# New timetable for the side work of a fused cross-attention, attention and expert block, and stack loads of 48 rows

## What was changed

Three things. The loads of a stack become 4 transfers of 48 rows in place of 12 of 16 rows; for that the parts lie in memory in the order of the stack's rows, with the part that occurs twice stored twice, and a store takes one part, so that the high part goes out before the low one is made. The tables are new: the work of the next batch is issued about 6 half-steps earlier, the stores and stack loads 4 to 7 earlier too (stack 3 stays), the projection to v moves from 36 half-steps before the batch's start to its first half-steps, also for batch 0, where it leaves the lead; the output projection of batches 0 and 1 moves 15 half-steps later and that of batch 2 stays. A few semaphore counts change with them, which are left out here.

```diff
-    qk_dram = nc.dram_tensor("qk_dram", (4, 2, P, S), fp32, kind="Internal").ap()
+    qk_dram = nc.dram_tensor("qk_dram", (4, H // 2, 3, DH, S), fp32, kind="Internal").ap()
...
+        def stacks_filled(g, b):
+
+            return (b * 4 + (0 if g else 8)) * 16 if b else 0
...
-        BLOCKS = {-92: ("cT", 0, 0), -90: ("cT", 1, 0), -89: ("xT", 0, 0), -88: ("xT", 1, 0), -82: ("gv", 0, 0),
-                  -81: ("V", 0, 0), -80: ("V", 0, 1), -78: ("Q", 0, 0), -77: ("Q", 0, 1), -76: ("V", 1, 0), -74: ("V", 1, 1), -73: ("Q", 1, 0), -72: ("Q", 1, 1),
-                  -68: ("Y", 0, 0), -66: ("Y", 0, 1), -65: ("Y", 1, 0), -64: ("Y", 1, 1), -50: ("sT", 0, 0), -49: ("sT", 1, 0),
-                  -46: ("q", 0, 0), -45: ("q", 0, 1), -44: ("q", 1, 0), -42: ("q", 1, 1), -41: ("k", 0, 0), -40: ("k", 0, 1), -38: ("k", 1, 0), -37: ("k", 1, 1),
-                  -36: ("v", 0, 0), -34: ("v", 0, 1), -33: ("v", 1, 0), -32: ("v", 1, 1), 72: ("O", 0, 0), 74: ("O", 0, 1), 75: ("O", 1, 0), 76: ("O", 1, 1)}
...
-        VECTOR = {-103: (("x", 0),), -101: (("x", 1),), -100: (("x", 2),), -98: (("x", 3), ("x", TT)),
-                  -93: (("scale", 0),), -92: (("scale", 1),), -91: (("scale", 2), ("scale", 3)), -88: (("cT", 0),), -86: (("cT", 1),), -81: (("gv", 0),),
-                  -79: (("V", 0),), -76: (("Q", 0),), -73: (("V", 1),), -71: (("Q", 1),), -65: (("Y", 0),), -64: (("x1", 0),), -62: (("x1", 1),),
-                  -63: (("Y", 1),), -61: (("x1", 2),), -60: (("x1", 3), ("x1", TT)), -56: (("src", 0), ("src", 1)), -54: (("src", 2), ("src", 3)),
-                  -43: (("q", 0),), -40: (("q", 1),), -38: (("k", 0),), -35: (("k", 1),), -33: (("v", 0),), -31: (("v", 1),),
-                  75: (("O", 0),), 76: (("r", 0),), 77: (("O", 1),), 78: (("r", 1),), 79: (("r", 2),), 80: (("r", 3), ("r", TT)),
-                  81: (("dot", 0),), 83: (("dot", 1),), 86: (("dot", 2),), 96: (("dot", 3),), 111: (("xn", 0), ("xn", 1)), 113: (("xn", 2), ("xn", 3))}
-        VECTOR.update({16 * g + 18 + i: ((part, g),) for g in range(G) for i, part in ((0, "av"), (1, "rec")) + (((4, "aT"),) if g % 2 else ())})
-        QUEUE = {-117: ("load", 0), -42: ("store", 0), -39: ("store", 1), -37: ("store", 2), -36: ("stack", (0, "q")), -34: ("store", 3),
-                 -31: ("stack", (0, "k")), -22: ("stack", (1,)), -6: ("stack", (2,)), 2: ("stack", (3,))}
+        BLOCKS = {-98: ("cT", 0, 0), -96: ("cT", 1, 0), -95: ("xT", 0, 0), -93: ("xT", 1, 0), -92: ("V", 0, 0), -90: ("V", 0, 1), -88: ("gv", 0, 0),
+                  -86: ("Q", 0, 0), -84: ("Q", 0, 1), -82: ("V", 1, 0), -81: ("V", 1, 1), -79: ("Q", 1, 0), -78: ("Q", 1, 1),
+                  -74: ("Y", 0, 0), -72: ("Y", 0, 1), -70: ("Y", 1, 0), -68: ("Y", 1, 1), -56: ("sT", 0, 0), -55: ("sT", 1, 0),
+                  -52: ("q", 0, 0), -51: ("q", 0, 1), -50: ("q", 1, 0), -48: ("q", 1, 1), -47: ("k", 0, 0), -46: ("k", 0, 1), -44: ("k", 1, 0), -43: ("k", 1, 1),
+                  -2: ("v", 0, 0), 0: ("v", 0, 1), 3: ("v", 1, 0), 5: ("v", 1, 1)}
...
+        VECTOR = {-109: (("x", 0),), -107: (("x", 1),), -106: (("x", 2),), -104: (("x", 3), ("x", TT)),
+                  -99: (("scale", 0),), -98: (("scale", 1),), -97: (("scale", 2), ("scale", 3)), -94: (("cT", 0),), -92: (("cT", 1),), -87: (("gv", 0),),
+                  -86: (("V", 0),), -83: (("Q", 0),), -79: (("V", 1),), -76: (("Q", 1),), -71: (("Y", 0),), -70: (("x1", 0),), -69: (("x1", 1),),
+                  -67: (("Y", 1),), -66: (("x1", 2),), -65: (("x1", 3), ("x1", TT)), -61: (("src", 0), ("src", 1)), -60: (("src", 2), ("src", 3)),
+                  -49: (("q", 0),), -46: (("q", 1),), -44: (("k", 0),), -41: (("k", 1),), 1: (("v", 0),), 6: (("v", 1),)}
+        for g in range(G):
+            VECTOR.update({16 * g + 18 + i: ((part, g),) for i, part in ((0, "av"), (1, "rec")) + (((4, "aT"),) if g % 2 else ())})
+        QUEUE = {-116: ("load", 0), -49: ("store", (0, 0)), -48: ("store", (0, 1)), -46: ("store", (1, 0)), -45: ("store", (1, 1)), -44: ("store", (2, 0)),
+                 -43: ("store", (2, 1)), -42: ("stack", (0, "q")), -41: ("store", (3, 0)), -39: ("store", (3, 1)),
+                 -36: ("stack", (0, "k")), -26: ("stack", (1,)), -13: ("stack", (2,)), 2: ("stack", (3,))}
         QUEUE.update({16 * g - 8: ("maxima", g) for g in range(G)})
-        GPSIMD = {-98: "ln0", -90: "bias", -59: "ln1", -53: "x1", -47: "residual", 80: "ln2", 113: "xf"}
+        GPSIMD = {-104: "ln0", -96: "bias", -64: "ln1", -58: "x1", -52: "residual"}
         GPSIMD.update({16 * g + 20: ("an", g) for g in range(G)})
+        OUT_BLOCKS = {87: ("O", 0, 0), 89: ("O", 0, 1), 91: ("O", 1, 0), 92: ("O", 1, 1)}
+        OUT_VECTOR = {90: (("O", 0),), 91: (("r", 0),), 92: (("r", 1),), 94: (("O", 1),), 95: (("r", 2),), 96: (("r", 3), ("r", TT)),
+                      102: (("dot", 0),), 104: (("dot", 1),), 105: (("dot", 2),), 107: (("dot", 3),), 109: (("xn", 0), ("xn", 1)), 111: (("xn", 2), ("xn", 3))}
+        OUT_GPSIMD = {96: "ln2", 111: "xf"}
+        LAST_OUT = 15
...
+        def out_at(table, u):
+
+            return [(b, table[u + LAST_OUT * (b == B - 2) - b * UNITS]) for b in range(B - 1) if u + LAST_OUT * (b == B - 2) - b * UNITS in table]
...
+            def store_qk(b, j, part):
+
+                if j == 0 and part == 0:
 
                     for g in range(G):
-                        wait(sp, stack_loaded[g], b * 192)
-                sp.wait_ge(lo_done, b * 4 + j + 1)
-                sp.dma_start(qk_dram[j, :, :, :].rearrange("h p n -> p h n"), HL[:, j, :, :].bitcast(fp32)).then_inc(qk_stored[j], 16)
+                        wait(sp, stack_loaded[g], stacks_filled(g, b))
+                sp.wait_ge((hi_done, lo_done)[part], b * 4 + j + 1)
+                for slot in (((0, 2), (1,)), ((0, 1), (2,)))[j // 2][part]:
+                    sp.dma_start(qk_dram[j, :, slot, :, :], HL[:, j, part, :].bitcast(fp32)).then_inc(qk_stored[j], 16)
...
-                for c in range(2):
-                    for i, (qpart, kpart) in enumerate(((0, 0), (1, 0), (0, 1))):
-                        at = 64 * c + 16 * i
-                        if "q" in sides:
-                            sp.dma_start(QS[at:at + DH, 2 * g:2 * g + 2, :].bitcast(fp32), qk_dram[c, qpart, 32 * g:32 * g + 32, :].rearrange("(r d) n -> d r n", d=DH))\
-                                .then_inc(stack_loaded[g], 16)
-                        if "k" in sides:
-                            sp.dma_start(KS[at:at + DH, 2 * g:2 * g + 2, :].bitcast(fp32), qk_dram[2 + c, kpart, 32 * g:32 * g + 32, :].rearrange("(r d) n -> d r n", d=DH))\
-                                .then_inc(stack_loaded[g], 16)
+                for side_of, to, first in (("q", QS, 0), ("k", KS, 2)):
+                    for c in range(2):
+                        if side_of in sides:
+                            sp.dma_start(to[64 * c:64 * c + 3 * DH, 2 * g:2 * g + 2, :].bitcast(fp32),
+                                         qk_dram[first + c, 2 * g:2 * g + 2, :, :, :].rearrange("r i d n -> (i d) r n")).then_inc(stack_loaded[g], 16)
...
             load_parts("q", 0, 0)
+            load_tokens(1)
             sp.wait_ge(lo_done, 2)
             load_parts("q", 1, 0)
-            load_tokens(1)
             for r in range(2):
                 for c in range(2):
                     sp.wait_ge(lo_done, 3 + c)
                     load_parts("k", c, r)
             for j in range(4):
-                store_qk(0, j)
+                for part in range(2):
+                    store_qk(0, j, part)
             for g in range(1, G):
                 load_stack(0, g)
...
                 pe.wait_ge(exp_done, 4 * r + 4)
+                if g % G == 0 and kc % 2 == 0:
+                    pe.wait_ge(v_done, b * 2 + kc // 2 + 1)
                 if kc == 0:
-                    if g % G == 0:
-                        pe.wait_ge(v_done, b * 2 + 2)
                     wait(pe, av_done, g)
...
-                for b, (task, i, half) in at(BLOCKS, u):
+                for b, (task, i, half) in at(BLOCKS, u) + out_at(OUT_BLOCKS, u):
                     side_work(task, i, half, b)
```

More of the change, by code:

```diff
@@ L226, in gated_block_kernel @@
         WIDE, PV_AFTER_WIDE = 208, 7
-        BLOCKS = {-92: ("cT", 0, 0), -90: ("cT", 1, 0), -89: ("xT", 0, 0), -88: ("xT", 1, 0), -82: ("gv", 0, 0),
[4 rows of a table removed]
-        EVICT = {-91: ("cT", 0), -89: ("cT", 1), -88: ("xT", 0), -87: ("xT", 1), -49: ("sT", 0), -48: ("sT", 1),
-                 -44: ("q", 0), -41: ("q", 1), -39: ("k", 0), -36: ("k", 1)}
-        VECTOR = {-103: (("x", 0),), -101: (("x", 1),), -100: (("x", 2),), -98: (("x", 3), ("x", TT)),
-                  -93: (("scale", 0),), -92: (("scale", 1),), -91: (("scale", 2), ("scale", 3)), -88: (("cT", 0),), -86: (("cT", 1),), -81: (("gv", 0),),
-                  -79: (("V", 0),), -76: (("Q", 0),), -73: (("V", 1),), -71: (("Q", 1),), -65: (("Y", 0),), -64: (("x1", 0),), -62: (("x1", 1),),
```

(60 more changed lines are left out.)

## The program it belongs to

```python
# cross attention, c = ctx, xn = layernorm(x)
qh = split(xn @ wq + bq) * gqw;  gq = qh.sum(seq)
kh = split(c @ wk + bk) * gq * gkw;  gk = kh.sum(seq)
x = x + tanh(g_xattn) * (merge(split(c @ wv + bv) * gk + qh) @ wo + bo)
# self attention, src = layernorm(x)
q, k, v = (src @ W + B for W, B in ((Wq, Bq), (Wk, Bk), (Wv, Bv)))      # 16 heads of 16
probs = softmax(q @ k.T * 16 ** -0.5);  attn = (probs @ v) @ Wo + Bo
y = layernorm(src + attn) * ln1_g + ln1_b
# experts: e = floor(y @ router_w + router_b) mod 4, one expert for each token
x = x + tanh(g_ffn) * layernorm(y + relu(y @ W1[e] + b1[e]) @ W2[e] + b2[e], ln2_g, ln2_b)
```

## Baseline

| what | value |
|---|---|
| median of three executions | 570.2 us (566.64 to 570.68) |
| profiled execution, its own time | 559.39 us |
| span in its profile | 557.4 us |
| TensorE matmul (PE) | 465.1 us busy, 83% |
| VectorE (DVE) | 390.9 us, 70% |
| ScalarE (ACT) | 243.4 us, 44% |
| GpSimd (POOL) | 207.7 us, 37% |
| stack loads `QS` and `KS` from `qk_dram` | 90 and 90, of 64 KB, 3.3 us to landing |
| stores to `qk_dram` | 16, of 512 KB, 4.0 us to landing |
| first and last score tile of the loop | start at 83.4 and 366.0 us |

### One profiled run, no edit

One profiled execution on the slowest core, in us unless ns is written; L12 is line 12 of the kernel. 1 busy time (PEld: TensorE's weight loads), 2 busy tenths in 40 slices (PEclk: granted clock), 3 DMA queues, 4 the chain that ended last, 5 costly groups with the idle time before them and its releaser, 6 DMA issues. The chain is left out here.

```text
span 557.4 us, 8313 instructions
## 1 busy us (share of the span) xinstructions
PE 465.1 (83%) x2535; PEld 273.5 (49%) x2535; DVE 390.9 (70%) x871; ACT 243.4 (44%) x483; POOL 207.7 (37%) x273
## 2 busy tenths in 40 slices
PE   3985999998999999999998698872399998988960
PEld 2633444344244344344342233232299888888960
DVE  4555579788688996889889879649856555554651
ACT  1021006655354563455566445691056554543620
POOL 4163003211003421414304619531556555555551
PEclk9997679999998996999999898796589999998995
DMA  8528450652193642263754930020211211111120
GB/s 231 146 67 269 131 64 4 228 185 80 44 152 96 221 162 84 91 113 46 218 179 136 194 113 2 2 78 0 75 30 58 62 55 46 58 46 51 61 52 16
DMA packets 40126, 54.99 MB, mean 99 GB/s; under 512 B 12685, under 2 KB 24475, under 8 KB 40092
## 3 DMA queue, kind: packets, MB, share of 16 engines
q1 hardware_dynamic: 34272, 38.37, 27.0%
q0 software_dynamic: 5328, 15.74, 8.9%
q10 hardware_dynamic: 492, 0.47, 0.3%
HBM read 36.73 MB, written 17.83 MB: 98 GB/s over the span
## 5 line engine op out<-in xcount | busy, mean ns | idle before, releaser
L741 DVE TENSOR_REDUCE mx<-amax 128x1 f32<-128x512 f32 x256 | 166.5, 678 | 42.9 <-PE amax L888 42.9
L593 ACT ACTIVATE probs<-sc 128x512 f32<-128x512 f32 x232 | 128.3, 596 | 155.7 <-PE sc L900 152.8
L888 PE MATMUL amax<-KS,QS 48*128 48x512 f32 x256 | 105.1, 493 | 12.2 <-DVE mx L741 6.2
L900 PE MATMUL sc<-QS,KS 50*128 50x512 f32 x232 | 91.6, 466 | 10.4 <-ACT probs L593 8.7
L900 PEld LDWEIGHTS sc<-QS,KS 50*128 50x128 f32 x232 | 36.8, 190 | 98.2 <-ACT probs L593 50.7
L888 PEld LDWEIGHTS amax<-KS,QS 48*128 48x128 f32 x256 | 41.4, 194 | 32.7 <-DVE mx L741 19.4
L1256 PE MATMUL amax<-W_hi,hid_hi 128*128 128x256 f32 x160 | 47.5, 297 | 4.7 <-DVE hid_lo L1156 4.5
L1256 PE MATMUL amax<-W_hi,hid_lo 128*128 128x256 f32 x160 | 45.9, 287 | 0.0
L1256 PE MATMUL amax<-W_lo,hid_hi 128*128 128x256 f32 x160 | 45.9, 287 | 0.0
L531 POOL TENSOR_TENSOR an<-av,rec 128x256 f32<-128x256 f32 x16 | 10.2, 638 | 87.7 <-DVE rec L730 87.6
L429 POOL TENSOR_SCALAR var_eps<-mv 128x4 f32<-128x4 f32 x12 | 2.8, 235 | 102.6 <-DVE mv L624 102.6
(11 more groups left out here) (223 smaller groups left out, 907.2 us busy)
## 6 DMA issues: line engine op xcount, KB each, us to landing
qk_dram<-HL SPq DMA_DIRECT2D x16, 512.0 KB, 4.0
QS<-qk_dram SPq DMA_DIRECT2D x90, 64.0 KB, 3.3
KS<-qk_dram SPq DMA_DIRECT2D x90, 64.0 KB, 3.3
W_sb<-in_L_ffn_W SPq DMA_DIRECT2D x8, 512.0 KB, 4.2
xc<-in_x SPq DMA_DIRECT2D x4, 512.0 KB, 3.5
xc<-in_ctx SPq DMA_DIRECT2D x4, 512.0 KB, 4.5
x_dram<-xc POOLq DMA_DIRECT2D x4, 512.0 KB, 3.5
res_dram<-t_a POOLq DMA_DIRECT2D x4, 512.0 KB, 3.9
```

The lines of the kernel that those rows point to most:

```text
L593: nc.scalar.activation(probs[:, n % 8, c * 512:(c + 1) * 512], score_bank(u)[:, :], ACT.Exp, scale=SCALE).then_inc(exp_done, 1)
L741: nc.vector.reduce_max(mx[:, to:to + 1], amax[m % 3][:, :], AX.X).then_inc(max_done, 1)
L888: nc.tensor.matmul(amax[m % 3][:, :], QS[rows, pair, chunk * P:(chunk + 1) * P], KS[rows, pair, :], start=True, stop=True).then_inc(A_full, 1)
L900: nc.tensor.matmul(score_bank(u)[:, :], KS[rows, pair, kc * P:(kc + 1) * P], QS[rows, pair, :], start=True, stop=True).then_inc(sc_full, 1)
```

## Timing with the edit

New time over old: 1.0717, so slower.

The changed kernel took 598.75 us (median of ten executions, 596.3 to 610.81) against 566.86 us of the kernel before (ten, 555.08 to 571.18): ratio 1.0717, 95% interval 1.0627 to 1.0806. The ratio takes only executions in the faster of two states that the executions of one kernel show, so it is not the ratio of the medians, which are 31.9 us or 5.6% apart. The kernel is slower by 6 to 7%: its shortest execution, 596.3 us, is longer than the longest of before. The profiled execution took 597.86 us, its span is 595.8 us against 557.4. The profile of before is of an execution 7.5 us under its median, so the two spans differ by more (38.4 us) than the medians do.

What follows compares the result with a forecast made beforehand. TensorE was taken to pace the kernel between 60 and 370 us, so only its idle time could be won. The terms -5.4 - 1 + 3 - 2 - 1 + 1 = -5.4 us gave 564.8 us, range 557 to 572.

Steps and rivals of the forecast that it cites:

- The doubled high parts and 48 small stores cost queue time at the start, about 1 us.: At the kernel's start, storing the high parts twice and issuing 48 small stores adds about 1 us of queue time.
- The way to slower that the forecast held for the strongest: First batch's twelve stores delay stacks 1 to 3, value projection precedes first scores: about 575 us; slower at all had 0.16.
- I take all 5.4 us: Score matmuls for the maxima waited 5.4 us for stack loads; fewer issues and earlier requests remove it all, -5.4 us.
- About 1 us more: SyncE's queue also delays the row maxima's way through memory; fewer load issues save about 1 us there.
- Up to 4.3 us worse, about 3 likely: Batch 0's value projection leaves the lead for the nearly full TensorE stretch from 80 us: +3 us, at most 4.3.
- The credit of 2 us for batch 3: Batch 3's value projection moves from a full stretch to one around 300 us, TensorE busy 8.01 of 10: -2 us.
- The timetable as a whole: Moved work in the loop: value projections +3 and -2 us, output projections only changing places, more even mix -1 us.

## Review

### Why the prediction was wrong

The forecast was 564.8 us, 5.4 us faster; the kernel took 598.75, outside the range of 557 to 572 us.

The main cause is the form of the new stores of q and k parts to memory. A store of 256 KB whose outermost dimension in memory is 8 kept 8 of the 16 DMA engines busy, at 203 GB/s where the old stores ran on 16 at 386 GB/s. With only the memory layout altered, so that 128 rows are outermost, the changed kernel took 567.2 us in place of 598.75 (the kernel before took 565.9 beside it). The kernel before with only the changed transfers took 603.8 us, and with the same transfers and 128 rows outermost 572.3 us. In each of these two pairs nothing but the layout differs, and each time it is worth 31.6 us, about the whole loss.

**"The doubled high parts and 48 small stores cost queue time at the start, about 1 us."** This is the step that failed. It counted issues and bytes and took the rate for granted. Bytes and issues did cost little: at the full rate, with the same bytes and number of stores, the old timetable gave 572.3 us beside 566.9 (ratio 1.0025, interval 0.9969 to 1.0081). The twelve stores of the first batch took 14.4 us to issue, and the first transfer behind them stood at 70.17 us in place of 57.15; and the cost was not at the start alone, where only 12 of the 48 stores stand, since each later batch's stores run in the middle of the batch before, in the queue that also carries the row maxima, which the scores need. The scores' waits for these maxima went from 1.5 to 24.9 us. The way to slower that the forecast held for the strongest named the late stacks of the first batch, one wait of 5.6 us, and put 575 us on it; it did not see the maxima behind the stores.

**The clock was left out.** The same 2535 matmuls were busy 485.4 us, 20.3 us longer. The stall of 9.2 us near 300 us, in which TensorE waited for row maxima, was followed by two stretches of 10 us at a granted clock of 0.50 and 0.52, the 1.2 GHz level. With the stores mended (128 rows outermost) this stall is gone, the three stretches from 300 to 330 us have a granted clock of 1.00, and the matmuls were busy 467.2 us: 18.2 of the 31.4 us that the span got shorter. The Trainium skill, page "TensorE: Matmul & The Clock Gate", section "What's actually happening", has the clock at 1.2 GHz once the engine has idled; the trace agrees for the fall in this stall. That does not account for the clock staying low while TensorE was busy 9.48 and 9.13 us of 10 behind the stall, nor for the half clock between 360 and 390 us of the changed kernel, where it was busy 9.7, 9.0 and 10.0 us of 10; both stay open. In this profile 23.6 us of added waits came with 20.3 us of added busy time, about as much again.

**"I take all 5.4 us" of the waits for stack loads**, since 4 loads a stack issue faster than 12. In the changed kernel 5.6 us of such waits were left. With mended stores (128 rows outermost, all else as in the changed kernel) they were gone in the new timetable, so the size was right there, but not the reason. In the old timetable, also with mended stores, the 48-row loads left them at 5.7 us: in the last batch the loads did issue in 4.3 us where 24 issues took 11.4, and the wait there fell from 3.1 to 1.7 us, but they began no earlier in the batch than before, behind row maxima that were not ready, and the other such waits grew from 2.3 to 3.9 us in all. The new timetable with the old loads of 16 rows had no such wait. Earlier requests took the waits away, larger loads did not. And the gain was given back: in the mended kernel the waits for maxima were 12.1 us against 1.5 before, 10.6 us more, and that kernel was no faster than before. That these waits alone made it so is not shown.

**"About 1 us more" from the maxima's shorter way.** The sign was wrong: these waits grew from 1.5 to 24.9 us, and were 12.1 us even with mended stores. One of them, at the last batch, comes with the new timetable: it took 4.0 us in the changed kernel, 4.8 with mended stores and 4.7 with the old transfers, and at most 0.7 us in the old timetable.

**"Up to 4.3 us worse, about 3 likely" for the first batch's value projection.** With it put back in the lead (stores mended) the kernel took 566.1 us against 567.2, with a first score 2.0 us earlier and a last score 1.3 us later. The term was about zero as far as these runs can tell. The credit of 2 us for batch 3 can't be seen either: that batch took 65.4 us with mended stores against 57.7 before, though more than this projection moved in it.

**The timetable as a whole** was forecast as nearly neutral. With the transfers of before it took 573.4 us beside 565.9, ratio 1.0216 (1.0104 to 1.0328): 1 to 3% slower. In the profiles it gained 5.3 us in the second batch and lost 5.8 and 6.4 in the third and fourth. Which of its moves does that was not tried.

### What to carry to other kernels

When a transfer's shape changes, look at its outermost dimension on both sides and then at the DMA row of the trace: here a digit of 5 where the old form had 9 was a halved rate (203 for 386 GB/s). A layout chosen for the load (stack rows in order) can spoil the store; here one order of dimensions served both, with 16 packets in flight in the stores and still 4 loads a stack. A short transfer on the critical path that is issued behind bulk stores pays for them (the maxima came back after 6.1 us in place of 3.5), so its issue and return times are the first thing to compare between two traces, and a TensorE stall of several us should be priced with the half clock that may follow it (20 us behind the stall of 9.2 us).

### What the runs showed of the hardware

- The destination `(8, 16, 512)` gave 8 packets in flight and 203 GB/s, `(128, 512)` 16 packets and 385 GB/s, with packets of 2 KB and 84 ns in both. The Trainium skill's page "DMA: Bandwidth & Descriptors" has in its section "Rules for kernel authors" the advice to put a dimension that is a multiple of 16 outermost; these runs put 31.6 us on it.
- SyncE soon feels slow transfers: of the first batch's twelve stores the first three took 0.61 to 0.73 us each to issue, and those from the fourth on 1.23 to 1.59 us (256 KB at 203 GB/s are 1.29 us), so all that SyncE had to issue afterwards was late too.
- Three times the bytes in a load (192 KB for 64 KB) cost no more to issue: 0.43 us for 0.42 (medians). They took longer to land: 4.0 (`QS`) and 5.0 us (`KS`) after the issue in the changed kernel, 3.3 us before.
